# A wait on the landing of the gather two places ahead, in two of a graph kernel's four passes

**Profile.** The page is one execution under the profiler, slowest core; times in us unless marked ns, Lnnn a source line. Parts: engine busy times, 40 slices in busy tenths (PEclk is TensorE's granted clock), DMA queues, the critical chain, the costliest instruction groups (busy, mean ns, idle before and its releaser), DMA issues.

```text
span 3237.0 us, 57876 instructions
## 1 busy us (share of the span) xinstructions
PE 3024.4 (93%) x18573; PEld 2472.3 (76%) x18573; DVE 2384.8 (74%) x8643; ACT 1753.4 (54%) x4617; POOL 2318.2 (72%) x2251
## 2 busy tenths in 40 slices
PE   6888998988998999789999999999999999999998
PEld 5766776767776776578888888878888887778786
DVE  6877878888887888648777777566666666677776
ACT  3657667767766766524444444344444445455544
POOL 6737777777777777757777777577777775577674
PEclk9989999999999999899999999999999999999999
DMA  6346776777777777866777777677777777667674
GB/s 200 113 156 213 231 217 213 239 213 226 226 220 218 222 226 235 272 194 208 214 217 213 212 215 211 197 215 226 220 225 224 227 222 245 229 214 228 204 226 141
DMA packets 329903, 693.18 MB, mean 214 GB/s; under 512 B 64598, under 2 KB 169500, under 8 KB 328698
## 3 DMA queue, kind: packets, MB, share of 16 engines
q1 hardware_dynamic: 215102, 392.17, 37.0%
q0 software_dynamic: 105680, 289.13, 31.5%
q10 hardware_dynamic: 8812, 8.11, 0.8%
HBM read 511.23 MB, written 177.95 MB: 213 GB/s over the span
## 4 chain that ended last, share of the span: by engine, by line
PE 64%; DMA 15%; DVE 8%; POOL 7%; issue 3%; ACT 3%; SPq 0%; ACTq 0%; DVEq 0%
PE PS L2579 24%; DMA Gs<-T,idx 12%; PE PS L2684 9%; POOL Gs L2758 7%; PE PS L2627 6%; PE PS L2629 6%; PE PS L2369 2%; PE PS L2530 2%; PE PS L2370 2%; PE PS L2669 2%; PE PS L2503 1%; PE PS L2557 1%; DVE R L1679 1%; PE PS L2342 1%; PE PS L2593 1%
## 5 line engine op out<-in xcount | busy, mean ns | idle before, releaser
L2758 POOL DMA_INDIRECT Gs<-T,idx x1782 | 1867.8, 1048 | 627.1 <-issue 264.1
L2579 PE MATMUL PS<-H,aw 128*128 128x256 f32 x4312 | 1096.6, 382 | 7.2 <-DMA aw<-AW 6.7
L2579 PEld LDWEIGHTS PS<-H,aw 128*128 128x128 f32 x4312 | 807.1, 190 | 124.8 <-issue 7.4
L2157 ACT ACTIVATE R<-Gs,wD 128x256 fp32r<-128x256 f32 x972 | 485.6, 507 | 705.6 <-PE PS L2629 382.6
L1679 DVE SCALAR_TENSOR_TENSOR R<-Gs,wD,R 128x256 fp32r<-128x256 f32 x972 | 469.0, 483 | 382.7 <-ACT R L2157 378.6
L2627 PE MATMUL PS<-Gs,M 128*128 128x257 f32 x1620 | 534.3, 414 | 92.2 <-DMA Gs<-T,idx 87.9
L2629 PE MATMUL PS<-R,Mr 128*128 128x512 f32 x972 | 562.3, 580 | 6.4 <-DVE R L1679 5.8
L2772 POOL DMA_INDIRECT G<-T,idx x312 | 322.8, 1035 | 169.4 <-DVE Mr L1992 55.4
L2684 PE MATMUL PS<-HH,cr 128*128 128x512 f32 x1617 | 432.5, 394 | 3.1 <-DVE cr L1949 2.7
L2627 PEld LDWEIGHTS PS<-Gs,M 128*128 128x128 f32 x1620 | 264.8, 194 | 147.4 <-DMA Gs<-T,idx 87.7
L2684 PEld LDWEIGHTS PS<-HH,cr 128*128 128x128 f32 x1617 | 304.6, 189 | 73.7 <-DVE cr L1949 4.0
(11 more groups left out here) (337 smaller groups left out, 4516.6 us busy)
## 6 DMA issues: line engine op xcount, KB each, us to landing
aw<-AW SPq DMA_DIRECT2D x308, 448.0 KB, 3.7
AW<-awp SPq DMA_DIRECT2D x264, 256.0 KB
AT<-atp SPq DMA_DIRECT2D x392, 128.0 KB
br<-AT SPq DMA_DIRECT2D x56, 896.0 KB, 5.5
Gs<-T,idx POOLq DMA_INDIRECT x1782
AT<-atf SPq DMA_DIRECT2D x49, 256.0 KB, 3.0
T<-H SPq DMA_DIRECT2D x96, 128.0 KB
cr<-AT SPq DMA_DIRECT2D x7, 1024.0 KB, 6.3
```

Of the source, the lines that this page charges most:

```text
L2157: e.activation(R[at_][:, 0:D], G[slot][:, 0:D], ACT.Copy, scale=wD[:, k // NC, k % NC:k % NC + 1]).then_inc(s_rw, 1)
L2579: ins = e.matmul(ps, aw[n_ % NAW][:, s_ % 7, :], rows_in(p)[:, s_, :], start=s_ == 0, stop=s_ == NBK - 1)
L2758: e.indirect_dma_start(G[slot][:, 0:D], None, TAB[p][0:N, :], bass.IndirectOffsetOnAxis(ap=idx[:, block_of(p, k), k % NC:k % NC + 1], axis ...
```

**Timings so far.**

| what | value |
|---|---|
| median of 3 runs | 3236.08 us (3219.94 to 3237.85) |
| the profiled execution's own time, and its span | 3238.91 us, 3237.0 us |
| granted TensorE clock, mean | 0.982 |
| busy share of the span: PE, DVE, ACT, POOL | 93%, 74%, 54%, 72% |
| DMA, mean over the span | 214 GB/s, 693.18 MB |
| gathers of line 2758 (passes 1 to 3) | 1782, mean 1048 ns on POOL |
| of them in passes 2 and 3 | 972 |

**Task.**

```python
edge_index = jnp.stack([src, dst])
x = _layernorm(x + _L0_gnn_ref(x, edge_index, weight, attn_l, attn_r), axis=-1)
x = _layernorm(x + _L1_gnn_ref(x, L1_gnn_W, edge_index), axis=-1)      # pass 1
x = _layernorm(x + _L2_gnn_ref(x, edge_index, edge_weight, W1, b1, W2, b2), axis=-1)  # passes 2 and 3
x = _layernorm(x + _L3_gnn_ref(x, L3_gnn_W, edge_index), axis=-1)      # pass 4

def gcn_layer(x, row, col, w, W, b, n):     # called twice in _L2_gnn_ref
    x = x @ W
    deg = jax.ops.segment_sum(w, col, num_segments=n)
    dinv = jnp.where(deg > 0, jax.lax.rsqrt(deg), jnp.zeros((), x.dtype))
    norm = dinv[row] * w * dinv[col]
    out = jax.ops.segment_sum(norm[:, None] * x[row], col, num_segments=n)
    return out + b
```

**Patch.** In passes 2 and 3, before gather k is issued, GpSimd waits for the semaphore that gather k-2 raises when its data have landed. The slots, the order of the gathers and all consumers stay as they are.

```diff
                 for k in range(chunks_of(p)):
                     slot, _ = gather_of(pass_gather(p, k))
                     slot_free(w, pass_gather(p, k))
+                    if p > 1 and k > 1:
+                        before, arrived = gather_of(pass_gather(p, k - 2))
+                        w.wait_ge(s_g[before], arrived)
                     e.indirect_dma_start(G[slot][:, 0:D], None, TAB[p][0:N, :],
                                          bass.IndirectOffsetOnAxis(ap=idx[:, block_of(p, k), k % NC:k % NC + 1], axis=0)).then_inc(s_g[slot], 16)
```

**Forecast.** TensorE was taken to bound passes 2 and 3 before, the landing of gathers after: 972 gathers x (1.85 - 1.35) us = 486 us, and 3236 + 486 = 3722 us. Predicted 3720 us, range 3520 to 3940.

**Effect.** The edit cost 22.9% of the run time.

| | before | after |
|---|---|---|
| median of 10 runs each | 3231.31 us (3219.94 to 3237.85) | 3969.34 us (3956.09 to 3980.46) |
| ratio, 95% interval | | 1.2287 (1.2266 to 1.2308) |
| span of the profiled execution | 3237.0 us | 3973.5 us |
| pass 2, first gather to last landing | 1395.9 to 2062.6 us | 1387.0 to 2419.1 us |
| pass 3, first gather to last landing | 2079.5 to 2717.6 us | 2430.9 to 3451.9 us |

What follows compares the result with a forecast made beforehand.

Steps and rivals of the forecast that it cites:

- TensorE bounds the passes before, and the landing would bound them after: Passes 2 and 3: TensorE busy 652.95 of 660 and 632.88 of 640 us; afterwards landing, 1.85 us a gather, sets the limit.
- Three to four gathers are in flight today: Passes 2 and 3 before the change: three to four gathers in flight, from chain times of 3.68, 5.02 and 4.46 us.
- A mean of 3.6 us from issue to landing with two in flight: Passes 2 and 3 after the change: a gather takes 3.6 us on average to land, with fewer requests queued.
- Some 0.1 us to wake GpSimd: Passes 2 and 3: waking GpSimd adds some 0.1 us to the 3.6 us landing, giving a gather every 1.85 us.
- the forecast's own sum for a landing of 4.1 us: Alternative sum for passes 2 and 3: a mean landing of 4.1 us gives a gather per 2.1 us and 3965 us.
- All of it lies on the path, and nothing comes back in pass 4: Nearly all of the 486 us added in passes 2 and 3 is on the path; pass 4 keeps its own gathers.
- The other side, queueing that vanishes with two in flight: Passes 2 and 3: landing falls to 2.6 us, TensorE stays the limit, about 3245 us; chance of within 0.5%: 0.05.

**Why the direction was right and the size was not.**

The forecast was 3720 us, between 3520 and 3940; 3969 were measured. The main cause of the 738 us: with two gathers in flight, the issue of gather k and the landing of gather k-2 form a loop of 3.28 us of landing plus 0.94 us until GpSimd starts the gather that it held (the restart), and a loop passed once per two gathers gives one gather per 2.11 us where the kernel needs one per 1.34. 970 x 0.77 us is 747 us. The last gather of pass 3 lands 734 us later than before. Runs that changed only the permitted number confirm the loop: 5706 us with one in flight (3.89 us a gather), 3969 with two (2.11), 3460 with three (1.58), and 3234, the time before, when the wait was on a landing long past. With the wait kept on every second gather alone, nine tenths of the loss stayed (3907 us): it is the loop that costs, and not the number of waits.

- *TensorE bounds the passes before, and the landing would bound them after.* Right: TensorE's dense products went from 58.4% of the chain of these passes to 0.6%, the landing of gathers from 9.9% to 73.6%.
- *Three to four gathers are in flight today.* Too many: a mean landing of 3.63 us at one gather per 1.37 us is 2.7 in flight. The pieces of the chain that this came from were the late gathers. It changed nothing in the sum.
- *A mean of 3.6 us from issue to landing with two in flight.* Too long: 3.28 us. The starting point was too high: the forecast came down to 3.6 from a median of 4.1 in pass 4 and from late gathers, where the mean of these passes was 3.65 before. The drop itself, 0.37 us, was no larger than the one allowed for. Alone this step would have made the forecast too high, by (3.60 - 3.28) / 2 x 970 = 155 us.
- *Some 0.1 us to wake GpSimd.* This is the step that failed. The mean was 0.94 us, and never below 0.74 but for one gather. (0.94 - 0.1) / 2 x 970 = 407 us more than forecast. The 0.1 us came from no row, though the trace before had some for it: in pass 1, 16 gathers that were held by a wait started 0.26 us behind its release. The two errors together are the 250 us that the forecast was short. That it was no more is luck, for they have opposite signs; and the forecast's own sum for a landing of 4.1 us, 3965 us, meets the measured time with both terms wrong. Of the 0.94 us, 0.48 come from how the wait is carried: as a separate instruction ahead of the gather it let the gather start 0.74 us after the landing, and attached to the gather's own instruction 0.26 us after it. With only the order of the two waits exchanged the kernel took 3770 us, 199 us less, which is inside the forecast range. The rest of the mean above either value is in gathers that were held up longer, mostly (0.16 of 0.19 us) those that followed the one before them after 0.30 us, so that its issue was what held them.
- *All of it lies on the path, and nothing comes back in pass 4.* Right: passes 2 and 3 grew by 365 and 383 us, while pass 4 took 522 us for 519.
- *The other side, queueing that vanishes with two in flight, so that a landing falls to 2.6 us.* It did not happen. With one in flight a gather still took 3.11 us, and with the dense products' loads cut to a seventh 2.97 us; the minimum in passes 2 and 3 of all these traces is about 2.7. A gather's time is mostly its own.

The Trainium skill, "DMA: Bandwidth & Descriptors", section "Anatomy of one DMA — SWDGE (gpsimd) path", gives about 2.0 us fixed plus the bytes at 436 GB/s; for 128 KB that is an estimate of 2.3 us. The traces have 2.7 us at the least and a mean of 3.0 with little other traffic, and the measurement decides; no run changed the size of a gather, so how it splits into a fixed part and a part by bytes is not shown here. The same section puts the sequencer's dispatch at about 50 ns and has any wait happen on the issuing sequencer; here the wait is seen there, but the gather starts 0.26 or 0.74 us behind it.

TensorE's granted clock fell from 0.99 and 1.00 to 0.93 and 0.87 in the two passes, with gaps before its chunk matmuls that it did not have before (241 us of idle time in all, for 6), and the mean dense matmul went from 382 to 406 ns. With 0.6% of the chain there, this looks like a consequence that cost next to nothing. That is argued from the chain and not shown: no run held the clock.

**What to carry to other kernels.**

A limit of n transfers in flight is a loop: its pace is at least (mean time from issue to landing + restart of the issuer after the wait) / n. With the 0.74 us of a held gather this gives 3.85, 2.01 and 1.40 us for one, two and three in flight, where 3.89, 2.11 and 1.58 were measured: unevenness adds to the sum, and the more so the nearer the loop comes to the issuer's own pace (1.25 us here). With a wait on the landing seven places ahead the loop cost nothing. The restart has to be read from a gather that was really held, not from back-to-back ones: a trace of back-to-back gathers showed 0.30 us between them, which says nothing about it. And where an instruction has two waits, try to have the one that ends last attached to the instruction, and the one that is met early ahead of it; here that was worth 199 us.

**What the runs showed of the hardware.**

- A gather that was held started 0.26 us after the release when the wait was part of its instruction, and 0.74 us when it was a separate instruction ahead of it. Those are the most frequent values: with the wait attached 60% started after 0.26 us and another 10% after 0.59. With one gather in flight and the separate wait 86% started after 0.74 us and nearly all others, 14%, after 1.03. When that separate wait was met while GpSimd still issued the gather before, it cost nothing: the next one followed after 0.30 us, as without it. The Trainium skill, "Perfetto Trace Analysis", section "Identifying Dependency Chains", notes that an instruction that waits on several engines may have EventSemaphore instructions put ahead of it with the further waits; the trace agrees, with 970 such instructions at line 92 where the kernel before had 5. Why some restarts take 0.3 us more stays open.
- The issue itself lasted longer in the gathers that started 0.74 us after a separate wait: 1.13 us on POOL, against 0.94 to 0.96 us in those that started after 1.03 us, back to back, or with the wait attached (medians).
- 128 gathered rows of 1 KB took 2.7 us from issue to landing at the least, with anything from no to three other gathers in flight, and means of 3.11, 3.28, 3.45 and 3.65 us with a limit of one, two, three and none but the slots. The traffic of the passes rose with them, from 75 to 213 GB/s, so these means are not of the number in flight alone. With most bytes of the 448 KB loads on the other queue taken away, 3.28 fell to 2.97 us.
- With one gather in flight TensorE was granted 0.66 and 0.65 of its clock, over the two passes, where it was busy 59% and 53% of the time with 0.9 us of idle time on average before a chunk's matmul. That is a mean between its two levels of 1.2 and 2.4 GHz.
